# Groups of split-precision products taken through TensorE in pairs

**Trace summary.** How to read it: one execution, slowest core, us unless ns; L and a number is a source line. 1 busy time by engine, 2 the same in 40 slices (tenths; PEclk the granted TensorE clock), 3 DMA queues, 4 the chain that set the end, 5 groups by cost and what they waited for, 6 DMA issues and landing times.

```text
span 2318.9 us, 27313 instructions; the slowest of 8 cores (2317.3 to 2318.9 us)
## 1 busy us (share of the span) xinstructions
PE 2300.4 (99%) x10288; PEld 1459.3 (63%) x10288; DVE 1066.8 (46%) x878; ACT 889.7 (38%) x857; POOL 562.7 (24%) x231
## 2 busy tenths in 40 slices
PE   7999999999999999999999999999999999999999
PEld 3666666666666666666666666666666666666665
DVE  7752555633543665343356535455133433333342
ACT  4534666423332433223233356653233332323331
POOL 0320003203233333233222100131242332323330
PEclk9999999999999999999999999999999999999999
DMA  5222323545532443232322222344342323233220
GB/s 165 78 84 67 99 92 109 155 127 161 139 118 82 102 134 110 79 113 72 111 73 82 80 76 87 113 136 137 109 128 81 109 73 110 82 109 99 83 91 10
DMA packets 64545, 235.70 MB, mean 102 GB/s; under 512 B 7168, under 2 KB 7184, under 8 KB 64416
## 3 DMA queue, kind: packets, MB, share of 16 engines
q1 hardware_dynamic: 64368, 233.86, 33.0%
q0 software_dynamic: 48, 0.10, 0.0%
HBM read 211.39 MB, written 22.54 MB: 101 GB/s over the span
## 4 chain that ended last, share of the span: by engine, by line
PE 98%; DMA 1%; DVE 1%; issue 0%; ACT 0%; SPq 0%; DVEq 0%; ACTq 0%
PE pg L470 96%; PE pg L436 1%; DMA e<-x0t 1%; PE pg L486 0%; DVE e L863 0%; PE pg L409 0%; PE pg L414 0%; PE pg L449 0%; PE pg L412 0%; SPq L262 0%; DVE e L1008 0%; DVE p L820 0%; ACT e L575 0%; DVE ub L795 0%; ACT ua L522 0%
## 5 line engine op out<-in xcount | busy, mean ns | idle before, releaser
L470 PE MATMUL pg<-q,ua 128*128 128x512 f32 x2560 | 611.7, 396 | 0.0
L470 PE MATMUL pg<-p,ua 128*128 128x512 f32 x2480 | 592.9, 396 | 0.6 <-DVE e L863 0.6
L470 PE MATMUL pg<-q,ub 128*128 128x512 f16 x2560 | 568.1, 380 | 0.0
L775 POOL TENSOR_TENSOR ub<-raw,ua 128x1024 f16<-128x1024 f32 x112 | 276.4, 2468 | 1170.9 <-ACT raw L528 1170.9
L470 PE MATMUL pg<-p,ub 128*128 128x512 f16 x2480 | 550.7, 380 | 0.8 <-ACT acc L639 0.8
L470 PEld LDWEIGHTS pg<-q,ua 128*128 128x128 f32 x2560 | 481.3, 188 | 106.6
L470 PEld LDWEIGHTS pg<-p,ua 128*128 128x128 f32 x2480 | 466.2, 188 | 104.3 <-issue 1.0
L522 ACT ACTIVATE ua<-raw 128x1024 fp32r<-128x1024 f32 x320 | 336.7, 1052 | 420.6 <-PE pg L470 415.0
L470 PEld LDWEIGHTS pg<-q,ub 128*128 128x128 f16 x2560 | 243.7, 98 | 304.3 <-issue 20.9
L470 PEld LDWEIGHTS pg<-p,ub 128*128 128x128 f16 x2480 | 236.2, 98 | 296.1 <-issue 21.9
L767 POOL TENSOR_TENSOR raw<-raw,w 128x1024 f32<-128x1024 f32 x112 | 289.3, 2583 | 535.0 <-DMA raw<-wt 479.1
(11 more groups left out here) (103 smaller groups left out, 767.0 us busy)
## 6 DMA issues: line engine op xcount, KB each, us to landing
raw<-wt SPq DMA_DIRECT2D x320, 512.0 KB, 3.7
e<-xT SPq DMA_DIRECT2D x32, 512.0 KB, 6.6
w<-wz SPq DMA_DIRECT2D x16, 512.0 KB, 4.1
y_d<-e SPq DMA_DIRECT2D x16, 512.0 KB, 5.7
e<-y_d SPq DMA_DIRECT2D x16, 512.0 KB, 5.3
outT<-e SPq DMA_DIRECT2D x15, 512.0 KB, 5.3
s_d<-e SPq DMA_DIRECT2D x11, 512.0 KB, 5.2
e<-s_d SPq DMA_DIRECT2D x11, 512.0 KB, 5.3
```

Source lines behind the costliest of these rows:

```text
L470: ins = tensor.matmul(hf(slot(gi), c), u[wn % NU][:, k * P:(k + 1) * P], kc(x, k, c), start=(t == 0 and k == 0), stop=(t == 1 and k == KC ...
L775: gpsimd.tensor_tensor(ub[wn % NU][:, :], raw[wn % NR][:, :], ua[wn % NU][:, :].bitcast(F32), OP.subtract).then_inc(p_u, 1)
```

**Starting point.**

| what | before |
|---|---|
| timed runs | 2320.44 and 2671.58 us |
| profiled execution, its own time | 2320.43 us |
| span of its slowest core (others from 2317.3) | 2318.9 us |
| TensorE products busy | 2300.4 us (99%) |
| share of the chain of waits that is TensorE | 98% |
| VectorE, ScalarE, GpSimd busy | 46%, 38%, 24% |
| granted TensorE clock of that core | 0.998 |
| f32 weight load, mean of one | 188 ns |
| f16 weight load, mean of one | 98 ns |

**Computes.**

```python
xn = layernorm(x)                                  # x: 8 x 2048 x 1024
# recurrent branch
gate, xa = split(xn @ w_in.T)
xc = causal_conv4(xa) + b_conv
forget, inp = split(xc @ w_gates.T + b_gates)
alpha = exp(-8 * softplus(forget_base) * sigmoid(forget))
u = sqrt(1 - alpha**2 + 1e-6) * sigmoid(inp) * xc
h[t] = alpha[t] * h[t-1] + u[t]
s = (gelu(gate) * h) @ w_out.T
# one of eight components for each output element
logits = xn @ sel_w.T + sel_b                      # 1024 x 8
n = argmax(logits, axis=-1)
f = (xn @ comp_w[n].T + comp_b[n])                 # taken element by element
out = x + s * silu(f)
```

**Modification.** TensorE takes two weighted groups together: the first term of both, then the second term of both. The kind that leads alternates from pair to pair. A group without a partner is taken alone. Waits for weights and slot stand at each group's first term, and `mm` is raised after its second. The last group, the first four, the sums, and the other engines' programs are as before.

```diff
-            def group(gi):
+            def begin(gi):
+
                 h, typ, a, n, wn = groups[gi]
-                x1, x2 = XC[h] if typ in ("f", "i", "s") else XN[h]
                 tensor.wait_ge(*ready(wn))
...
                 for s, v in freed(gi - NS):
                     tensor.wait_ge(s, v)
 
-                terms = [(ua, x1), (ub, x2)] if gi % 2 == 1 else [(ub, x2), (ua, x1)]
-                for t, (u, x) in enumerate(terms):
-                    for k in range(KC):
-                        for c in range(2):
-                            ins = tensor.matmul(hf(slot(gi), c),
-                                                u[wn % NU][:, k * P:(k + 1) * P],
-                                                kc(x, k, c), start=(t == 0 and k == 0),
-                                                stop=(t == 1 and k == KC - 1))
-                ins.then_inc(mm, 1)
+            def term(gi, t, lead):
+
+                h, typ, a, n, wn = groups[gi]
+                u, x = (ua, ub)[t], (XC[h] if typ in ("f", "i", "s") else XN[h])[t]
+                for k in range(KC):
+                    for c in range(2):
+                        ins = tensor.matmul(hf(slot(gi), c), u[wn % NU][:, k * P:(k + 1) * P],
+                                            kc(x, k, c), start=(t == lead and k == 0),
+                                            stop=(t != lead and k == KC - 1))
+                if t != lead:
+                    ins.then_inc(mm, 1)
+
+            def pair_of_groups(gi, lead):
+
+                begin(gi)
+                term(gi, lead, lead)
+                begin(gi + 1)
+                term(gi + 1, lead, lead)
+                term(gi, 1 - lead, lead)
+                term(gi + 1, 1 - lead, lead)
+
+            def group(gi, lead):
+                begin(gi)
+                term(gi, lead, lead)
+                term(gi, 1 - lead, lead)
...
-            for gi, (h, typ, a, n, wn) in enumerate(groups):
-                if gi < 4:
-                    continue
+            lead, gi = 1, 4
+            while gi < len(groups):
+                typ = groups[gi][1]
                 if typ == "ln1":
                     sums(gi, e[2])
                 elif typ == "ln2":
                     sums(gi, e[3])
                 elif gi + 1 == len(groups):
                     last_group(gi)
-                else:
-                    group(gi)
+                elif groups[gi + 1][1] in WEIGHTED and gi + 2 < len(groups):
+                    pair_of_groups(gi, lead)
+                    lead, gi = 1 - lead, gi + 1
+                else:
+                    group(gi, lead)
+                    lead = 1 - lead
+                gi += 1
```

**Forecast.** TensorE was taken to bound the kernel, busy 2300.4 of 2318.9 us. From 2320.4 us, 2 came off for fewer changes of kind and 3.6 were added for the opening's wait: 2322 us, range 2314 to 2332.

**Outcome.** Run time went up by 1.6%.

| | before | changed |
|---|---|---|
| first comparison, median | 2320.39 us | 2360.64 us |
| ratio | | 1.0158, 95% interval 1.013 to 1.0186 |
| the same two kernels compared once more, later | 2320.51 us | 2335.96 us |
| ratio there | | 1.0065, interval 1.0043 to 1.0086 |

The change makes the kernel slower, by 40 us in the first comparison and by 15 us in the second one. Both are outside the forecast range of 2314 to 2332 us. In some executions of every kernel here, the one before included, the cores of one die or of both run for long at a lower granted clock and the time is up to 18% longer; they are left out of the ratios.

A forecast was written before the change was run, and what follows sets the result against it.

The forecast's parts named there:

- The price of a change of kind: TensorE's switches between f32 and f16 products: 0.02 to 0.03 us per cycle, so some 78 cycles fewer bring 2 us.
- The wait at the opening: At the first such pair, TensorE's 0.61 us wait for the convolution: 16 f32 products now come behind it, adding 3.6 us once.
- Later there is room: Behind the opening: a gate's slot, released at 283.5 and reused at 293.95, has 10.5 us; the two shifts take 7.1.
- The rival in the forecast: Gate stage: TensorE waits about 3.5 us at each of 16 rounds, 2378 us; chance 0.03 for slower by over 2%.

**Why the prediction was wrong.**

**The main cause.** The change cost 40 us in the first comparison and 15.45 in the second. The 15.45 us, common to both, come from waits: the pairs make TensorE wait three times, for 4.3, 3.4 and 3.9 us on a core of the first profile, and its granted clock is 0.50 for some microseconds behind each wait. With 242 of 315 groups kept in pairs and only these waits taken away, the kernel took 2318.67 us against 2320.8 before; with the pairs kept only where they cause the waits, it took 2338.79 us against 2320.83. The changed kernel in full took 2335.96 us against 2320.51 on the same chip. That the waits and the lower clock behind them make these 15.45 us is shown. The rest of the first comparison, 24.7 us, is a stretch at a granted clock of 0.81, and why it came is not shown.

**What is open.** The first comparison gave 2360.64 us, 24.7 more than the second. In the profiled execution they lie in one stretch of 160 us at a granted clock of 0.81, on two cores, right behind the third wait; two to eight cores of nearly every execution had the same mean clock, 0.983. The kernel before can have had none of it in that comparison, at 2319.92 to 2321.08 us, and the changed kernel had none when it was run again, in the three executions that give its time. So it came neither with the program alone nor with the hour alone. Kernels with only the last wait and pairs elsewhere, with all three waits and few pairs, and with two artificial waits and no pairs did not have it either, but this excludes little, as the changed kernel itself did not have it by then. That the third wait sets it off is only what the order in one trace suggests, and another trace speaks against it: in an execution of 2560.37 us of the kernel without the first wait, a pair of cores fell to the same 0.81 some 750 us after TensorE's last wait. The kernel before also has executions at that level, of 2739.09 us with 0.813 to 0.815 on four cores. The 24.7 us may thus be a short piece of a lower clock that any of these kernels can meet; why the changed kernel met it in nearly every execution of one comparison was not settled.

**The price of a change of kind** was forecast at 0.02 to 0.03 us per cycle of 32 products of each kind, 2 us in all. It was about right: four groups went from 28.40 to 28.36 us, and with the waits gone and 242 of 315 groups still in pairs the kernel gained 2.1 us, which would be some 2.8 us for all 315 (an estimate).

**The wait at the opening**, for the convolution, was forecast to grow by 3.6 us, since the 16 products that stood ahead of it would come behind it. It grew from 0.61 to 4.3. With that one pair alone the kernel lost 5.8 us, though. The term put the lower clock behind the wait at nothing; in the trace 16 products took 4.93 us there instead of 3.45.

**The step that failed** is the sentence "Later there is room", by which the pairs behind the opening would cost TensorE no wait. It looked at one release, that of a gate group's PSUM slot, with 10.5 us of room, and took 7.1 off for the group that ends half a group later and the one that starts half a group earlier. For that kind of slot it was right; two rows of core 2 of the changed kernel, a gate's evacuation and the reuse of its slot:

```profile
268.48 1.02 ACT L615 ACTIVATE e<-pg 128x1024 f32<-128x1024 f32 x1
...
273.12 3.62 PE L472 MATMUL pg<-q,ub 128*128 128x512 f16 x16
```

From 269.5 to 273.12 there are 3.6 us left. But the tightest release was another, the f16 weights of the second block's third choice group, which VectorE makes only after the last round of the recurrence. Before the change they were ready at 396.6 us and wanted at about 400.2, so they had 3.6 us of room, and the same shifts, half a group later at one end and half a group earlier at the other, took about 7. They were ready at 404.2 and wanted at 401.1. The chain could not catch up in between, as its round of 21.5 us is no shorter than the 21.3 us of three groups of TensorE. With pairs in the second half's gate stage alone the wait was 4.35 us and the kernel lost 6.6 us.

**The rival in the forecast**, a wait in each of the 16 rounds of gate, forget and input groups at 2378 us, looked at the right stage for the wrong moment: TensorE waited in none of the rounds, and one set of weights was late just behind the last round of each half.

**The range** of 2314 to 2332 us had no room for a second and third wait or for a clock that falls behind them, so it missed 2335.96 us as well as 2360.64.

**What to carry to other kernels.**

A reordering that saves little on the bounding engine must be checked against every release that it moves, not against one: for each semaphore that the engine waits for, the room before the change stands against how much later its input ends plus how much earlier it is wanted. Look first behind the longest chain that has no slack of its own, because there a shift given at its start arrives undiminished many rounds later. And price a wait of TensorE of some 4 us with the clock behind it: in the kernel with the three waits and few pairs, TensorE idled 12.7 us longer and 18.0 us were lost.

**What was not expected of the hardware.**

The waits of 3.2 to 5.4 us inside an otherwise full program (140 of them on the cores of nine traces) cost another 1.1 to 3.0 us in the 16 products behind them, at a granted clock that fell to 0.50, whether a pair caused the wait or a semaphore put there on purpose. Three of them, of 3.36, 3.37 and 3.61 us, cost nothing more: the 16 products behind took 3.75 us, and the clock stayed at 1.00. The stretch at 0.81 fell on neighbouring pairs of cores and not on whole dies, and lasted 160 us with TensorE busy throughout. In the execution of 2560.37 us named above, 0.81 came by such pairs too: one pair of a die had it until some 1550 us, the other from some 1150 us on.

VectorE's making of `ub` took 1437 ns on average in the changed kernel and 1275 before. In the kernel with 242 groups in pairs and no such waits it also took 1437, so it belongs to the pairs and costs nothing while TensorE does not wait for it. Single ones take 3.36 us in both kernels; the one at 393.26 before overlaps GpSimd's subtraction (3.32 us from 392.21). The Trainium skill, "GPSIMD Engine Reference", section "Key points", says that GpSimd shares its SBUF interfaces with VectorE and contends with VectorE instructions that read two SBUF inputs, as this one does; the trace fits that, and no run here isolated it.
